# Both additions of a group on VectorE, shift and row numbers on ScalarE, groups two slots later, the second table spread, last sends first

### What does this kernel compute?

```python
x = _layernorm(x + _L0_attn_ref(x, ...))            # 32 sequences of 256 tokens, D = 256, 8 heads
x = _layernorm(x + _L0_xattn_ref(x, ctx_1024, ...)) # 120 context rows, 4 heads
# _L0_ffn_ref: 8 experts, the best 2 of each token
probs = jax.nn.softmax(x_flat @ router_w.T, axis=-1)
weights, indices = jax.lax.top_k(probs, 2)
hidden = jax.nn.relu(jnp.einsum('nc,ecf->nef', x_flat, w1))
out_all = jnp.einsum('nef,efc->nec', hidden, w2)
sel = jnp.take_along_axis(out_all, indices[:, :, None], axis=1)
x = _layernorm(x + jnp.sum(sel * weights[:, :, None], axis=1))
```

### Which lines change?

VectorE makes both additions of a group; the shift is made on ScalarE, from a negated mean that VectorE writes; the cast of the row numbers (`bdest`) goes from VectorE's `down` to ScalarE's `up`. All groups stand two slots later. The three steps of `table2` are spread over VectorE's slots 8 to 10. The roots whose place would be among the last slots wait behind the last sends, and VectorE normalizes the second half of the last group.

```diff
@@ DVE_TAIL
-    ("up", 6, None), ("rank", 0, 15), ("table2", 0, None), ("table2", 1, None), ("table2", 2, None),
-    ("down", 5, None), ("rT", 8, None), ("up", 7, None), ("down", 6, None), ("rT", 9, None), ("up", 8, None),
-    ("down", 7, None), ("rT", 10, None), ("up", 9, None), ("down", 8, None), ("rT", 11, None), ("up", 10, None),
+    ("up", 6, None), ("rank", 0, 15), ("down", 5, None), ("rT", 8, None), ("table2", 0, None),
+    ("up", 7, None), ("down", 6, None), ("rT", 9, None), ("table2", 1, None), ("up", 8, None), ("down", 7, None),
+    ("table2", 2, None), ("rT", 10, None), ("up", 9, None), ("down", 8, None), ("rT", 11, None), ("up", 10, None),
@@ placing of the groups
-        PLACE = [max(EARLY + E + 3 + 3 * p, done_before(p) + 3) for p in range(C_GROUPS)]
+        PLACE = [max(EARLY + E + 5 + 3 * p, done_before(p) + 3) for p in range(C_GROUPS)]
@@ SyncE, before the rows of a slot are loaded over those of six slots ago
                     sp.wait_ge(bempty[4 + n % 2], (n - RING) // 2 + 2)
+                    sp.wait_ge(bdest_ready, n - RING + 1)
@@ ScalarE
+            def b_dest(g, s):
+                n = g * RING + s
+                if n >= SENDS:
+                    act.wait_ge(by_sent[n % SENDS], (n // SENDS) * (16 * T))
+                nc.scalar.copy(bdest[:, n % SENDS, :], bx[:, s, :, D + 1]).then_inc(bdest_ready, 1)
+
             def b_up(g, s):
...
+                b_dest(g, s)
             def c_norm(p, half):
                 q = p % CQ
                 if half == 0:
-                    act.wait_ge(cshift_ready, p + 1)
+                    act.wait_ge(crstd_ready, p + 1)
+                    act.wait_ge(cneg_ready, p + 1)
+                    for i in range(CB * T):
+                        nc.scalar.activation(cshift[:, q, i:i + 1], cneg[:, q, i:i + 1], ACT.Identity,
+                                             scale=crstd[:, q, i:i + 1]).then_inc(cshift_ready, 1)
+                    act.wait_ge(cshift_ready, CB * T * (p + 1))
...
@@ VectorE
                     dve.wait_ge(by_sent[s % SENDS], (g * (RING // SENDS) + s // SENDS) * (16 * T))
-                nc.vector.tensor_copy(bdest[:, s, :], bx[:, s, :, D + 1])
...
-            def c_sum(p):
+            def c_sum(p, j):
...
             def c_mean(p):
...
+                nc.vector.tensor_scalar(cneg[:, q, :], cmv[:, q, :, 0], -1.0, None, ALU.mult).then_inc(cneg_ready, 1)
                 nc.vector.tensor_scalar(cve[:, q, :], cmv[:, q, :, 1], 4.0 * EPS, None, ALU.add).then_inc(cve_ready, 1)
-            def c_shift(p):
-                q = p % CQ
+            def c_norm_last():
+
+                p, q = C_GROUPS - 1, (C_GROUPS - 1) % CQ
                 dve.wait_ge(crstd_ready, p + 1)
-                nc.vector.scalar_tensor_tensor(cshift[:, q, :], cmv[:, q, :, 0], -1.0, crstd[:, q, :], ALU.mult,
-                                               ALU.mult).then_inc(cshift_ready, 1)
+                for i in range(T, 2 * T):
+                    last = nc.vector.tensor_scalar(csum[:, q, i, :], csum[:, q, i, :], cmv[:, q, i, 0:1], crstd[:, q, i:i + 1],
+                                                   ALU.subtract, ALU.mult)
+                last.then_inc(last_half, 1)
             work = []
             for p in range(C_GROUPS):
-                work += [(PLACE[p] - 1, lambda p=p: c_sum(p)), (PLACE[p], lambda p=p: c_stats(p, 0)), (PLACE[p] + 1, lambda p=p: c_stats(p, 1)),
-                         (PLACE[p] + 2, lambda p=p: c_mean(p)), (PLACE[p] + 3.5, lambda p=p: c_shift(p))]
+                work += [(PLACE[p] - 1, lambda p=p: c_sum(p, 0)), (PLACE[p], lambda p=p: c_stats(p, 0)),
+                         (PLACE[p], lambda p=p: c_sum(p, 1)), (PLACE[p] + 1, lambda p=p: c_stats(p, 1)),
+                         (PLACE[p] + 2, lambda p=p: c_mean(p))]
+            work += [(PLACE[-1] + 3, c_norm_last)]
@@ GpSimd
                 pool.wait_ge(bempty[4 + s % 2], due)
+                pool.wait_ge(bdest_ready, g * RING + s + 1)
...
-            def c_sum(p, j):
...
+            def behind(place):
+
+                return place if place < USED or place > USED + 1 else USED + 1
...
-                work += [(PLACE[p], lambda p=p: c_sum(p, 1)),
-                         (PLACE[p] + 3, lambda p=p: c_root(p))]
+                work += [(behind(PLACE[p] + 3), lambda p=p: c_root(p))]
```

More of the change, by code:

```diff
@@ L360, in build @@
             .rearrange("p (s t c) -> p s t c", s=SENDS, t=T)
-        bdest = sb("bdest", [P, RING, T], I32)
+        bdest = sb("bdest", [P, SENDS, T], I32)
         cy_units = [a_rows[:, k, :, :].rearrange("p t c -> p (t c)") for k in range(3)] + \
@@ L377, in build @@
         crstd = sb("crstd", [P, CQ, CB * T])
+        cneg = sb("cneg", [P, CQ, CB * T])
         cshift = sb("cshift", [P, CQ, CB * T])
@@ L429, in build @@
         filled_ready = sem("filled_ready")
+        bdest_ready = sem("bdest_ready")
+        last_half = sem("last_half")
+        cneg_ready = sem("cneg_ready")
         tab_pad_ready = sem("tab_pad_ready")
@@ L1153, in c_store @@
             def c_store(p):
-                act.wait_ge(cout_ready, 2 * p + 2)
+                if p + 1 < C_GROUPS:
+                    act.wait_ge(cout_ready, 2 * p + 2)
+                else:
+                    act.wait_ge(cout_ready, 2 * p + 1)
+                    act.wait_ge(last_half, 1)
                 act.dma_start(out_groups[p], csum[:, p % CQ, :, :].rearrange("p (b t) c -> p b (t c)", b=CB))\
@@ L1159, in _ @@
             for p in range(C_GROUPS):
-                work += [(PLACE[p] + 4.2, lambda p=p: c_norm(p, 0)), (PLACE[p] + 5.2, lambda p=p: c_norm(p, 1)),
-                         (PLACE[p] + 6.2, lambda p=p: c_store(p))]
+                work += [(PLACE[p] + 4.2, lambda p=p: c_norm(p, 0))]
+                if p + 1 < C_GROUPS:
+                    work += [(PLACE[p] + 5.2, lambda p=p: c_norm(p, 1))]
+                work += [(PLACE[p] + 6.2, lambda p=p: c_store(p))]
             b_passes([b_rows_T, b_up, None], work)
@@ L1596, in c_sum @@
                     dve.wait_ge(cout_stored[q], 16 * (p // CQ))
-                dve.wait_ge(cy_loaded[q * CB], 16 * (p // CQ) + 16)
-                nc.vector.tensor_tensor(csum[:, q, 0:T, :].rearrange("p t c -> p (t c)"), cy(q, 0, 0), cy(q, 0, 1),
-                                        ALU.add).then_inc(csum_ready[0], 1)
+                dve.wait_ge(cy_loaded[q * CB + j], 16 * (p // CQ) + 16)
+                nc.vector.tensor_tensor(csum[:, q, j * T:(j + 1) * T, :].rearrange("p t c -> p (t c)"), cy(q, j, 0), cy(q, j, 1),
+                                        ALU.add).then_inc(csum_ready[j], 1)
             def c_stats(p, j):
@@ L1674, in b_send @@
                 pool.wait_ge(bempty[4 + s % 2], due)
+                pool.wait_ge(bdest_ready, g * RING + s + 1)
                 for t in range(T):
-                    pool.indirect_dma_start(results, bass.IndirectOffsetOnAxis(ap=bdest[:, s, t:t + 1], axis=0),
+                    pool.indirect_dma_start(results, bass.IndirectOffsetOnAxis(ap=bdest[:, (g * RING + s) % SENDS, t:t + 1], axis=0),
                                             by[:, s % SENDS, t, :], None).then_inc(by_sent[s % SENDS], 16)
```

### What did one profiled run look like?

The page is one execution under the profiler, slowest core; times in us unless marked ns, Lnnn a source line. Parts: engine busy times, 40 slices in busy tenths (PEclk is TensorE's granted clock), DMA queues, the critical chain, the costliest instruction groups (busy, mean ns, idle before and its releaser), DMA issues.

```text
span 1227.6 us, 33347 instructions
## 1 busy us (share of the span) xinstructions
PE 1050.0 (86%) x10984; PEld 861.9 (70%) x10984; DVE 923.0 (75%) x2634; ACT 829.9 (68%) x2542; POOL 420.1 (34%) x418
## 2 busy tenths in 40 slices
PE   3357999999999999999999999996886998888881
PEld 2235676777767777677677776775675998888881
DVE  3536587787787877868678687787679887999993
ACT  1545778878888788887888878876453554555552
POOL 0001022331422304314133141341345555667674
PEclk9568999999999999999999999999898999999996
DMA  4041010110101101011011010110425556777764
GB/s 108 1 155 28 2 29 28 42 58 11 53 30 40 52 10 53 34 36 53 9 53 43 28 53 17 44 42 12 147 70 159 169 158 201 246 244 257 240 224 171
DMA packets 60101, 104.63 MB, mean 85 GB/s; under 512 B 14393, under 2 KB 23353, under 8 KB 60025
## 3 DMA queue, kind: packets, MB, share of 16 engines
q1 hardware_dynamic: 39560, 59.37, 15.8%
q0 software_dynamic: 12960, 35.54, 7.9%
q10 hardware_dynamic: 7504, 8.76, 2.2%
HBM read 55.50 MB, written 48.14 MB: 84 GB/s over the span
## 4 chain that ended last, share of the span: by engine, by line
PE 54%; DVE 22%; issue 8%; ACT 6%; DMA 4%; POOL 3%; DVEq 1%; SPq 1%; ACTq 0%; POOLq 0%
PE bank L652 30%; PE bank L712 4%; ACT bank L1044 3%; DVE sb_nmax L1264 3%; PE bank L861 3%; PE bank L775 3%; PE bank L742 2%; PE bank L891 2%; DVE sb_w L1576 2%; DVE sb_qk_area L1562 2%; POOL expert_results L1676 2%; PE bank L737 1%; DVE sb_cshift L1617 1%; PE bank L906 1%; PE bank L881 1%
## 5 line engine op out<-in xcount | busy, mean ns | idle before, releaser
L652 PE MATMUL bank<-sb_split_area 128*128 128x256 f32 (+1 forms) x1728 | 300.8, 327 | 16.1 <-DVE sb_split_area L1231 13.0
L652 PEld LDWEIGHTS bank<-sb_split_area 128*128 128x128 f32 x1728 | 252.8, 193 | 53.9 <-issue 20.5
L1044 ACT ACTIVATE bank<-bank,sb_nmax 128x256 f32<-128x256 f32 x512 | 231.5, 461 | 67.3 <-DVE sb_nmax L1264 67.3
L1668 POOL DMA_INDIRECT expert_rows<-sb_x,sb_place x128 | 126.3, 986 | 261.8 <-DVE sb_place L1461 225.6
L1676 POOL DMA_INDIRECT expert_results<-sb_w,sb_bdest x142 | 144.4, 1017 | 98.8 <-DVE sb_w L1576 73.2
L1264 DVE TENSOR_REDUCE sb_nmax<-bank 128x2 f32<-128x512 f32 x256 | 158.9, 684 | 8.8 <-PE bank L712 8.0
L1650 POOL TENSOR_TENSOR sb_rstd<-sb_var_eps,sb_minus_half 128x2 f32<-128x2 f32 x64 | 48.0, 752 | 336.5 <-DVE sb_var_eps L1319 336.5
L652 PE MATMUL bank<-sb_qk_area 128*128 128x256 f32 x852 | 126.2, 300 | 38.0 <-DVE sb_qk_area L1562 38.0
L1062 ACT ACTIVATE sb_w<-bank 128x512 f32<-128x512 f32 x256 | 133.1, 623 | 31.7 <-PE bank L742 31.7
L652 PEld LDWEIGHTS bank<-sb_qk_area 128*128 128x128 f32 x852 | 111.9, 200 | 44.3 <-DVE sb_qk_area L1562 44.2
L652 PE MATMUL bank<-sb_split_area,sb_bhT 128*128 x852 | 119.0, 291 | 2.4 <-DVE sb_bhT L1567 2.2
(11 more groups left out here) (192 smaller groups left out, 2056.9 us busy)
## 6 DMA issues: line engine op xcount, KB each, us to landing
sb_self_rows<-expert_rows SPq DMA_DIRECT2D x71, 258.0 KB, 3.2
sb_self_rows<-in_x SPq DMA_DIRECT2D x16, 512.0 KB, 3.9
out<-sb_pads ACTq DMA_DIRECT2D x16, 512.0 KB, 3.1
sb_a_rows<-expert_results SPq DMA_DIRECT2D x12, 512.0 KB, 5.6
sb_w<-in_L_ffn_w SPq DMA_DIRECT2D x2, 2048.0 KB, 12.4
sb_x<-expert_results SPq DMA_DIRECT2D x8, 512.0 KB, 6.5
sb_ctx_tm<-in_ctx SPq DMA_DIRECT2D x16, 240.0 KB, 4.1
expert_results<-sb_w,sb_bdest POOLq DMA_INDIRECT x142, 3.8
```

The source lines that it names most:

```text
L652: mm = pe.matmul(dst, lhs(a, c), rhs(b, c), start=(c == 0 and a == b), stop=(c == C - 1 and a == 1))
L1044: last = nc.scalar.activation(ps[:, t * S:(t + 1) * S], ps[:, t * S:(t + 1) * S], ACT.Exp, bias=nmax[:, b, t, h:h + 1], accum_out=esum[:, ...
L1668: pool.indirect_dma_start(lists, bass.IndirectOffsetOnAxis(ap=place[:, i, k:k + 1], axis=0), x2[:, k, i, :], None).then_inc(rows_sent, 16)
```

### What were the times without the change?

| | before |
|---|---|
| median of three runs (lowest to highest) | 1229.24 us (1228.33 to 1231.12) |
| the profiled execution's own time | 1229.41 us |
| its span | 1227.6 us |
| busy PE / DVE / ACT / POOL | 1050.0 / 923.0 / 829.9 / 420.1 us |
| mean granted TensorE clock | 0.948 |
| chain that ended last | PE 54%, DVE 22%, issue 8%, ACT 6%, DMA 4%, POOL 3% |

### Faster or slower?

Faster: a run takes 2.3% less time than it did.

| | before | after |
|---|---|---|
| median (lowest to highest) | 1229.28 us (1228.33 to 1231.12, 4 runs) | 1201.04 us (1198.65 to 1201.92, 4 runs) |
| ratio, 95% interval | | 0.9769 (0.9752 to 0.9785) |
| the profiled execution's own time | 1229.41 us | 1200.84 us |
| its span | 1227.6 us | 1199.0 us |
| PE / DVE / ACT / POOL busy | 1050.0 / 923.0 / 829.9 / 420.1 us | 1042.7 / 908.2 / 846.8 / 400.8 us |

What follows compares the result with a forecast made beforehand. The prediction took VectorE to set the pace where group work runs, and TensorE right after the table. It summed 1229 - 14 - 5 - 3 + 5, with 2 us more for pushed group work, to 1210 us, range 1200 to 1221 us.

Steps and rivals of the forecast that it cites:

- the 2 us for pushed work: Kernel end: group work pushed behind the last slot was named as 2 us more in the sum.
- The step that booked 2.0 us a group to the shift: VectorE's group work: removing the shift (1.26 us) and the wait ahead of it (about 0.7 us) saves 2.0 us.
- The term of 11.4 us a group, 14 us in all: Slots with groups: one group and three slots fall from 12.48 to 11.4 us, about 14 us over some 13 groups.
- The half microsecond added for the root and ScalarE's new operations: Group period: taken as 11.4 instead of about 10.9 us, for the root and seven small ScalarE operations.
- The first group's wait: First group's addition: its 5.46 us wait for data should go with places two slots later, about 5 us gained.
- 3 us from sending first: Kernel end: last sends no longer stand behind a root and an addition of 1.24 us, about 3 us gained.
- The spread table: Second table: finishing it behind seven more VectorE stages delays the row load and TensorE, about 5 us lost.
- The prediction's rival, 1236 us: Slots with groups: GpSimd's root and ScalarE's new block stall VectorE, period about 13.3 us, 1236 us; slower given 0.05.

### Why the time fell by 28 us, and where the prediction held

The forecast was 1210 us within 1200 to 1221; measured were 1201.04 us, inside the range but at its edge, 9 us better than the point. The terms of the forecast, as they are worded, give 1214 us and not 1210 (1229 - 14 - 5 - 3 + 5 + 2): the 2 us for pushed work are named as a cost and were taken off. By its terms the forecast missed by 13 us, half of it among the slots.

**The main cause.** Among the slots VectorE sets the pace, and once a group it stood at the end of a chain on GpSimd: two sends (0.95 and 0.96 us), the root (1.05 us), the addition of half 1 (1.27 us). It waited 0.72 us for the root, and its shift then ended only when the addition ended, 1.25 us later. The change takes both the addition and the shift off that chain, and 33 slots with 11 groups shrink from 139.87 to 122.07 us. That it is the chain is shown: with the addition alone put back on GpSimd the kernel took 1221.96 us, and VectorE waited 2.08 us a group for its result; with the shift put back as well 1219.52 us, no slower; and with the addition on GpSimd but one slot earlier, so that it no longer stood behind the root, 1199.41 us, as fast as the changed kernel. So it isn't the engine on which the addition runs, but when its result is there.

**The step that booked 2.0 us a group to the shift had the right sum and the wrong owner.** The prediction took the shift and the wait ahead of it for what held VectorE up, and the second addition for a price to be paid. The shift put back alone, with both additions on VectorE, took 0.16 us behind a wait of 0.64 us, and the kernel 1206.68 us, 5.6 us slower. The other 1.1 us were the addition's. Taking only the shift away gains nothing in the slots: 138.80 us for those 33 slots without it against 138.56 with it, both with the addition on GpSimd. That the step's number held is luck: the change happened to move the addition too. The shift is long only beside a GpSimd addition: 1.26 us when the addition had begun 0.06 us earlier, 0.16 us without one. The Trainium skill, "SBUF — State Buffer", section "Who interferes with whom", says that a VectorE instruction with two SBUF inputs contends with a GpSimd instruction that reads SBUF, and that the order of issue decides which of the two is blocked; the trace agrees. That blocking is real, and in the shift it cost nothing, as VectorE's next operation needed the addition's result.

**The term of 11.4 us a group, 14 us in all, was too cautious.** The plain sum of VectorE's issue times, 10.9 us, was what came: 10.89 us between two additions in the chain, 11.1 us on average with the few waits for group data (122.07 / 11). The half microsecond added for the root and ScalarE's new operations didn't appear: on ScalarE the shift is four operations of 0.286 us listed, 0.85 us in a row, and the cast 0.18 us, and no VectorE idle time in that stretch is put down to either engine. With the six slots ahead of that stretch (2.8 us) the slots gained 20.6 us, not 14. The Trainium skill, "ScalarE: Activation LUTs", section "What ACT_TABLE_LOAD costs", gives 186 ns for an activation with immediate scale and bias, 93 ns more for each pointer operand and 0.833 ns a column, by estimate about 280 ns for one operation of the shift; the trace agrees (286).

**The first group's wait: 5 us forecast for placing the groups two slots later, 6.2 us read** between the transposes of two slots on TensorE (9.46 to 3.29 us). Before, TensorE not only stood still there but also ran its next twelve matmuls in 2.93 us, where the same twelve took 1.68 us a slot later. With the places alone put back the wait was there again (5.16 us) and the kernel took 1206.62 us.

**The end: 3 us from sending first, less 2 us for group work pushed behind the last slot; measured 5.1 us gained.** Of these, 2.7 us fall behind VectorE's last weighted result (22.6 us to the end before, 19.8 after), where the sends go out, close to the 3. The other 2.4 us fall ahead of it, within the last slots (12.3 and 10.0 us from slot 70's transposes): before, VectorE stood there behind GpSimd's chain once more (0.72 us of wait and 1.28 us of shift). The 2 us for pushed work failed: GpSimd and ScalarE did that work while the last group's data was on its way, for which VectorE waited 6.25 us (after; start us, length us, idle before):

```profile
1189.28 0.69 DVE L1621 TENSOR_TENSOR sb_pads<-sb_qxT 128x512 f32<-128x512 f32 x1 [6.25 <-DMA sb_qxT<-expert_results]
```

The end was read from the two traces and not undone by itself.

**The spread table: 5 us lost by forecast, about 4 us measured** (4.4 us from slot 9 to 12 in the traces; put back in one piece the kernel took 1197.02 us). The order of events was right: slot 11's rows can be fetched only behind the finished table, VectorE finished it seven stages later, and from there on TensorE was the limit (slots 12 to 30 take 59.32 us in both kernels), so that the loss stayed. But the size came out by another road than a delay of 5 us. The table's last step ended 5.2 us later (952.02 us, 946.86 before), yet slot 11's rows landed only 1.0 us later (958.25 and 957.23 us), as the table's own load took less time. Counted from slot 9's transposes slot 11 started 2.2 us later (20.47 us, 18.32 before). The other 2.2 us are slot 11 itself, which took 5.59 us instead of 3.35. TensorE stood still for some 9 us in both kernels, 9.40 us before and 8.93 after, and ran slowly behind it at a lower granted clock; before, this lay ahead of slot 11, while slot 11's rows were still on their way, and after, it fell on slot 11.

The prediction's rival, 1236 us, needed the root to stop VectorE for its whole length and ScalarE to delay the casts that VectorE needs; no idle time of VectorE in that stretch is put down to either engine.

What stays open: the cast of the row numbers was not put back by itself. With addition and shift both put back, the 33 slots took 138.56 us against 139.87 before, so cast and later places together are worth some 1.3 us there while the chain stands. Another 1.1 us were gained ahead of slot 9.

### What carries over to other kernels?

Before an operation is moved off a saturated engine, look at what that engine would wait for next: if the next operation stands behind the same slow chain on another engine, the idle time only changes its name. Often the cheaper cure is order: here one place earlier in GpSimd's list was worth as much as moving the work. And work that a later load depends on is finished first, not spread, where the engine that is fed by that load is the limit.

### What was not expected of the hardware?

The second table's small load (0.6 KB) took unlike times. In the kernel before it was issued at 948.46 us, right behind eight writes of 258 KB on the same queue, and SyncE went on at 953.49 us, 5 us later; after the change it was issued 2.3 us behind the last of those writes and took 2.30 us. This gave back some 2 us of what the spread table costs. With the table in one piece the load was again issued right behind the writes (at 946.64 us), and the rows were fetched 5.25 us behind it, against 3.58 us with the spread table. That the writes ahead of it are the reason is argued from the order, not shown.

TensorE's pause is paid twice, as wait and as clock, in both kernels. Before, in the 5 us behind the 9.40 us without a matmul, the granted clock is 0.60 on average (us, then busy time and instructions of PE, PEld, DVE, ACT, POOL, then granted clock, DMA share, GB/s):

```profile
949.00:954.00 5.00, 5.00 (x27) 5.00 (x28) 3.35 (x9) 1.22 (x2) 3.84 (x4) 0.60 0.67 199
```

The stretches after, the pause first, then slot 11, then the rest:

```profile
943.00:958.00 15.00, 4.09 (x32) 3.63 (x31) 10.90 (x33) 1.78 (x4) 11.65 (x12) 0.84 0.67 230
958.00:964.00 6.00, 5.71 (x30) 5.71 (x31) 2.08 (x3) 1.88 (x4) 0.16 (x1) 0.56 0.58 163
964.00:1007.00 43.00, 43.00 (x368) 43.00 (x367) 37.38 (x66) 24.53 (x52) 24.47 (x26) 1.00 0.52 151
```

Behind the 8.93 us without a matmul the granted clock is 0.56 on average, most of the stretch at the lower level of 1.2 GHz, and slot 11 takes 5.59 us (958.29 to 963.88) where the next takes 3.29 at 2.4 GHz. Before, the slow matmuls cost little: TensorE was done with them at 957.1 us, as slot 11's rows landed (957.23 us). After, they were slot 11's own.
